# Regrouping the attention and routing steps of a fused embedding, attention and expert kernel

## The edit

The second half of the values goes to bank 6 (shared with a half of the routed rows' turning, with new waits), and TensorE does it ahead of the turning of the next rows. Router, choice, count, ranks and places of a group are all in one step, where ranks and places were a step later; TensorE's ranks come at the end of the step, and VectorE makes the places between the reciprocal and the product of the weights. GpSimd issues five sends ahead of the scales and three behind, where it was three and five. The addition of epsilon goes from GpSimd to VectorE. ScalarE's tanh of the gap moves behind the second values, and in the step after the last group behind the first weight pieces and the last routed norm.

```diff
...
         SPLIT_FIRST = 3
         BIAS_OPS = 3 * 3 + 11
         LAST_LAG = 3
+        VALUES_IN = (3, 6)
         ROUTED_AFTER = 3
-        SENT_FIRST = 3
+        SENT_FIRST = 5
 
         def pat_cols(i):
             if i < EARLY_PATCHES:
...
                 act.wait_ge(a_vm, g * 2 + (half + 1))
                 wait(act, a_om, g * 2 - 1 + half)
                 act.activation(a_v[:, 2 * half:2 * half + 2, :],
-                               bank[3][0:SEQ, :].rearrange("p (k d) -> p k d", k=2), ACT.Silu).then_inc(a_vs, 1)
+                               bank[VALUES_IN[half]][0:SEQ, :].rearrange("p (k d) -> p k d", k=2), ACT.Silu)\
+                    .then_inc(a_vs, 1)
 
             def routed_norm(g):
                 act.wait_ge(m_bias, g + 1)
...
                 if has(g + 1):
                     rows_turned(g + 1, 0)
                     rows_turned(g + 1, 1)
-                if has(g - 2):
-                    weight(g - 2)
                 if has(g):
                     act.activation(warm[:, 1:2], minus_half[0:1, 0:1], ACT.Silu)
                     gate_values(g, 1)
                 if g - 1 == GROUPS - 1:
                     for k in range(SPLIT_FIRST):
                         upper_weights(k)
-                if has(g - 1):
+                    routed_norm(g - 1)
+                if has(g - 2):
+                    weight(g - 2)
+                if has(g - 1) and has(g):
                     routed_norm(g - 1)
 
             for g in range(GROUPS + LAST_LAG):
...
                     lower_input(i + 2, 0)
                     lower_input(i + 2, 1)
 
-            def rsqrt(which, turn_):
-                mv_, rs = both_mv[:, which, :], both_rs[:, :, which]
-                pool.tensor_scalar(rs[:, 1, :], mv_[:, :, 1], EPS, None, ALU.add).then_inc(b_var, 1)
-                pool.wait_ge(b_var, turn_ + 1)
+            def rsqrt(which):
+                rs = both_rs[:, :, which]
                 return pool.tensor_tensor(rs[:, 0, :], rs[:, 1, :], minus_half[0:SEQ, which], ALU.pow)
 
             def norm_ahead(g):
                 wait(pool, a_norm, g)
                 pool.wait_ge(a_stats, g + 1)
-                rsqrt(slice(0, GB), g).then_inc(rstd_done, 1)
+                rsqrt(slice(0, GB)).then_inc(rstd_done, 1)
 
             def routed_scale(g):
                 wait(pool, m_norm, g)
                 pool.wait_ge(m_stats, g + 1)
-                rsqrt(slice(GB, 2 * GB), ROUTED_AFTER + g).then_inc(rstd_done, 1)
+                rsqrt(slice(GB, 2 * GB)).then_inc(rstd_done, 1)
 
             def both_scales(ahead, routed):
                 wait(pool, a_norm, ahead)
                 pool.wait_ge(a_stats, ahead + 1)
                 wait(pool, m_norm, routed)
                 pool.wait_ge(m_stats, routed + 1)
-                rsqrt(slice(0, 2 * GB), ahead).then_inc(rstd_done, 1)
+                rsqrt(slice(0, 2 * GB)).then_inc(rstd_done, 1)
 
             def send_rows(g, first, last):
                 if first == 0:
...
                 mm.then_inc(a_qkm, 1)
 
             def values(g, half):
-                wait(pe, a_vs, g * 2 + half)
-                pe.matmul(bank[3][0:SEQ, :], bv_ones[:, :], bv_rows[:, :], start=True, stop=False, skip_group_check=True)
+                wait(pe, a_vs, g * 2 - 1 + half)
+                to = bank[VALUES_IN[half]]
+                if half:
+                    wait(pe, m_trc, (g - 2) * 2 + 1)
+                    if g == 0:
+                        pe.wait_ge(rows_n, STEPS)
+                pe.matmul(to[0:SEQ, :], bv_ones[:, :], bv_rows[:, :], start=True, stop=False, skip_group_check=True)
                 for b in range(2 * half, 2 * half + 2):
                     for d in range(DC):
-                        mm = pe.matmul(bank[3][0:SEQ, (b % 2) * D:(b % 2 + 1) * D], a_nt[:, d, b * SEQ:(b + 1) * SEQ],
+                        mm = pe.matmul(to[0:SEQ, (b % 2) * D:(b % 2 + 1) * D], a_nt[:, d, b * SEQ:(b + 1) * SEQ],
                                        wv_s[:, d, :], start=False, stop=(d == DC - 1), skip_group_check=True)
                 mm.then_inc(a_vm, 1)
 
...
             def turn_routed(g, d):
                 pe.wait_ge(m_norm, g + 1)
                 wait(pe, m_trc, g * 2 + (d - 1))
+                if d == 0:
+                    pe.wait_ge(a_vs, min(g + 2, GROUPS) * 2)
                 if d == 1 and has(g + 2):
                     pe.wait_ge(a_trc, (g + 2) * 2 + 1)
                 for b in range(GB):
...
                     query_key(g)
                 if has(g):
                     values(g, 0)
-                if has(g - 3):
-                    ranks(g - 3)
                 if has(g - 2):
                     turn_routed(g - 2, 0)
                     turn_routed(g - 2, 1)
...
                     attended(g - 1, 1)
                 if has(g - 2):
                     router(g - 2)
+                if has(g):
+                    values(g, 1)
                 if has(g + 1):
                     turn_rows(g + 1, 0)
                     turn_rows(g + 1, 1)
-                if has(g):
-                    values(g, 1)
-                if has(g + 1):
                     bias_scores(g + 1)
+                if has(g - 2):
+                    ranks(g - 2)
 
             bias_scores(0)
             for g in range(GROUPS + LAST_LAG):
...
 
             rows_of = lambda g: h_all[:, bass.ds(g * GB, GB), :]
 
-            def norm_stats(src, st, mv_, chain, stats_sem):
+            def norm_stats(src, st, mv_, chain, stats_sem, var=None):
                 for b in range(GB):
                     v = chain.inc(dve.bn_stats(st[:, b, :], src[:, b, :]))
                 for b in range(GB):
                     chain.wait(v - GB + 1 + b)
                     i = dve.bn_aggr(mv_[:, b, :], st[:, b, :])
+                if var is not None:
+                    chain.wait(chain.inc(i))
+                    i = dve.tensor_scalar(var, mv_[:, :, 1], EPS, None, ALU.add)
                 i.then_inc(stats_sem, 1)
 
             def norm_ahead_stats(g):
                 dve.wait_ge(ld_h, g * 32 + 32)
                 wait(dve, a_bias, g)
-                norm_stats(rows_of(g), a_st, a_mv, Chain(dve, a_bn, 4, g), a_stats)
+                norm_stats(rows_of(g), a_st, a_mv, Chain(dve, a_bn, 5, g), a_stats, a_rs[:, 1, :])
 
             def norm_bias(g):
                 dve.wait_ge(rstd_done, g + 1)
...
                         dve.wait_ge(seq_stored[2 + half], 16 * len(rows_out[half]) * GROUPS // 2)
                 dve.wait_ge(a_h2, g * 2 + 2)
                 wait(dve, m_bias, g)
-                norm_stats(rows_of(g), m_st, m_mv, Chain(dve, m_bn, 4, g), m_stats)
+                norm_stats(rows_of(g), m_st, m_mv, Chain(dve, m_bn, 5, g), m_stats, m_rs[:, 1, :])
 
             def routed_bias(g):
                 dve.wait_ge(rstd_done, ROUTED_AFTER + g + 1)
...
                     norm_bias(g + 1)
                 if has(g + 2):
                     norm_ahead_stats(g + 2)
-                if has(g - 3):
-                    place_rows(g - 3)
                 if g - 2 == GROUPS - 1:
                     lower_weights(0)
                 if has(g):
...
                     routed_stats(g - 1)
                 if has(g - 2):
                     choose(g - 2)
+                    count(g - 2)
                 if has(g - 1):
                     routed_bias(g - 1)
-                if has(g - 2):
-                    count(g - 2)
                 if has(g):
                     invert(g)
+                if has(g - 2):
+                    place_rows(g - 2)
+                if has(g):
                     weigh(g)
 
             for g in range(GROUPS + LAST_LAG):
...
```

More of the change, by code:

```diff
@@ L488, in build @@
         w_upper, w_lower, f_raw, f_low = sem("w_upper"), sem("w_lower"), sem("f_raw"), sem("f_low")
-        a_bn, b_var, m_bn, m_seq = sem("a_bn"), sem("b_var"), sem("m_bn"), sem("m_seq")
+        a_bn, m_bn, m_seq = sem("a_bn"), sem("m_bn"), sem("m_seq")
         a_stats, rstd_done, a_norm = sem("a_stats"), sem("rstd_done"), sem("a_norm")
```

## The computation

```python
def attention(x):                       # x is the layer norm of h
    qk = silu(x @ wqk + bqk)
    q, k = qk * gamma[0] + beta[0], qk * gamma[1] + beta[1]
    v = silu(x @ wv + bv)
    sim = q @ k.T / 512 + rel_pos_bias
    return where(causal, 0.0, (1 + erf((sim - mu) / (std * sqrt(2)))) * 0.5) @ v   # causal: above the diagonal

def ffn(x):                             # x is the layer norm of h
    top_vals, top_idx = top_k(x @ w_router.T, 2)
    rw = softmax(top_vals)
    y = stack([(silu(x @ w_gate[e].T) * (x @ w_up[e].T)) @ w_down[e].T for e in range(8)])
    return layernorm(sum(rw[..., None] * take(y, top_idx))) * ln_gamma + ln_beta

h = h + attention(layernorm(h))
h = h + ffn(layernorm(h))
```

## Baseline

| | |
|---|---|
| time, median of 3 runs | 1065.2 us (1064.4 to 1065.85) |
| the profiled execution's own time / span of its trace | 1067.32 us / 1065.4 us |
| busy: PE / DVE / ACT / POOL | 87% / 80% / 67% / 66% |
| 515 to 565 us: PE, DVE, ACT, POOL busy | 45.92, 38.14, 40.76, 16.64 us; clock granted 1.00 |
| 565 to 612 us | 42.98, 35.56, 36.70, 33.73 us; 0.93 |
| 612 to 641 us | 22.20, 21.95, 15.78, 21.47 us; 0.88 |
| 641 to 680 us | 7.60, 23.80, 14.28, 29.57 us; 0.50 |
| chain that ended last, 470 to 760 us | the largest shares: GpSimd's sends (L1233) 8.8%, TensorE's values (L1470) 7.0% |

### Its profile

How to read it: one execution, slowest core, us unless ns; L and a number is a source line. 1 busy time by engine, 2 the same in 40 slices (tenths; PEclk the granted TensorE clock), 3 DMA queues, 4 the chain that set the end, 5 groups by cost and what they waited for, 6 DMA issues and landing times.

```text
span 1065.4 us, 22303 instructions
## 1 busy us (share of the span) xinstructions
PE 930.0 (87%) x5934; PEld 817.1 (77%) x5934; DVE 853.3 (80%) x2084; ACT 710.1 (67%) x1661; POOL 700.3 (66%) x761
## 2 busy tenths in 40 slices
PE   4979999999999999998889982399999999999900
PEld 3779999999999999998666762278887888878800
DVE  1568999999999999998677775487778777787748
ACT  1568777888788878665687855166666666666623
POOL 5537877688667776898516677456666656666646
PEclk8999999999999999999999985599999999999965
DMA  9552001000200000022158227223333333333364
GB/s 269 162 159 60 1 6 66 1 2 1 71 2 1 2 26 2 11 61 59 38 187 295 69 70 237 75 51 52 54 51 56 50 53 53 51 54 50 45 151 140
DMA packets 54769, 75.76 MB, mean 71 GB/s; under 512 B 9366, under 2 KB 46996, under 8 KB 52630
## 3 DMA queue, kind: packets, MB, share of 16 engines
q1 hardware_dynamic: 32926, 49.47, 15.4%
q0 software_dynamic: 16640, 18.53, 10.6%
q10 hardware_dynamic: 5112, 6.59, 2.3%
HBM read 45.38 MB, written 29.14 MB: 70 GB/s over the span
## 4 chain that ended last, share of the span: by engine, by line
PE 72%; DVE 7%; ACT 6%; POOL 5%; issue 4%; DMA 4%; SPq 0%; POOLq 0%; ACTq 0%; DVEq 0%
PE bank L1340 17%; PE bank L1404 9%; PE bank L1634 6%; PE bank L1643 5%; PE bank L1642 4%; PE bank L1660 3%; PE bank L1637 3%; PE bank L1662 3%; PE bank L1661 3%; PE bank L1649 3%; POOL xrows L1233 2%; DMA arena_b<-in_patches 2%; PE bank L1470 2%; PE bank L1388 2%; DVE arena_b L1807 2%
## 5 line engine op out<-in xcount | busy, mean ns | idle before, releaser
L1807 DVE SCALAR_TENSOR_TENSOR arena_b<-bank,sml,arena_b 128x304 f32<-128x304 f32 (+2 forms) x384 | 194.2, 523 | 11.5 <-ACT arena_b L810 8.3
L1340 PE MATMUL bank<-xt_hi,w_hi 128*128 128x308 f32 x512 | 161.6, 316 | 2.9 <-ACT arena_b L828 1.4
L1340 PE MATMUL bank<-x_low,w_hi 128*128 128x308 f32 x512 | 155.8, 304 | 0.0
L1340 PE MATMUL bank<-xt_hi,w_lo 128*128 128x308 f32 x512 | 155.5, 304 | 0.0
L2130 DVE TENSOR_TENSOR wd_half_a<-arena_b,wd_half_a 128x256 fp32r<-128x256 f32 x128 | 111.6, 910 | 44.1 <-ACT wd_half_c L1040 37.9
L1135 POOL TENSOR_TENSOR y_lo<-arena_b,y_hi 128x308 fp32r<-128x308 f32 x128 | 109.0, 860 | 32.3 <-ACT y_hi L834 32.1
L1270 POOL TENSOR_TENSOR wd_half_b<-arena_b,wd_half_b 128x256 fp32r<-128x256 f32 x64 | 46.9, 733 | 126.0 <-ACT wd_half_b L1040 126.0
L1141 POOL TENSOR_TENSOR u_halves<-arena_b,u_halves 128x308 fp32r<-128x308 f32 x128 | 107.1, 851 | 32.6 <-ACT arena_b L822 32.5
L1263 POOL DMA_INDIRECT yrows<-arena_a,dest_i x64 | 99.9, 1560 | 14.0 <-issue 11.0
L1340 PEld LDWEIGHTS bank<-xt_hi,w_hi 128*128 128x128 f32 x512 | 96.5, 188 | 6.8 <-DVE arena_b L1807 4.7
L1233 POOL DMA_INDIRECT xrows<-arena_b,slot_i x64 | 77.8, 1216 | 33.8 <-issue 26.6
(11 more groups left out here) (231 smaller groups left out, 2983.2 us busy)
## 6 DMA issues: line engine op xcount, KB each, us to landing
arena_b<-xrows SPq DMA_DIRECT2D x64, 129.5 KB, 2.1
wg_raw<-in_w_gate SPq DMA_DIRECT2D x4, 1024.0 KB, 7.6
yrows<-arena_b SPq DMA_DIRECT2D x1, 3648.0 KB, 20.8
h_all<-seq SPq DMA_DIRECT2D x8, 448.0 KB
w_raw<-in_w_in SPq DMA_DIRECT2D x3, 1024.0 KB, 4.9
arena_b<-in_w_down SPq DMA_DIRECT2D x3, 1024.0 KB, 9.4
wu_raw<-in_w_up SPq DMA_DIRECT2D x2, 1024.0 KB, 7.6
wu_s<-in_w_up SPq DMA_DIRECT2D x2, 1024.0 KB, 8.4
```

What stands on the lines that cost most here:

```text
L1340: mm = pe.matmul(out_, in_half(w, layer, d, slice(c * P, (c + 1) * P)), x[:, d, :], start=(k == 0), stop=(k == len(pairs) - 1))
L1807: dve.scalar_tensor_tensor(acc[:, :, back_:TXT], x[:, :, 0:TXT - back_], conv_w(s // GROUPS, c, tap), acc[:, :, back_:TXT], ALU.mult, ALU. ...
```

## Measured

Change in run time: -0.68%.

The changed kernel took 1059.34 us (median of 8 runs, 1055.9 to 1060.91), the kernel before 1066.26 us beside it (8 runs, 1064.4 to 1067.43): a ratio of 0.9932 (95% interval 0.9912 to 0.9952), 6.9 us less. The profiled execution took 1057.85 us, its span is 1056.1 us.

A forecast was written before the change was run, and what follows sets the result against it. GpSimd's nearly saturated row sends at the end of the attention stage were taken as the bound. Fewer sends 2.8 plus earlier last scale 2.4 minus slow sends 1.6 gave about 3.6 us less: 1061.6 us, range 1058.2 to 1065.2.

The forecast's parts named there:

- The end is set by GpSimd's sends: End of the attention stage: GpSimd's 64 indirect row sends, nearly saturated, set the time; experts wait for the last.
- Turning last saves 0.45 us a step: Attention steps: ScalarE copies the turning's first half while the second runs, about 0.45 us a step, 3 us over seven.
- Five sends ahead of the scale save 2.8 us: GpSimd's tail: 19 sends instead of 21 behind the last scale, 2.8 us saved if that scale isn't later.
- Places made a step earlier only keep GpSimd fed: GpSimd's first sends: they start some 2 us sooner, but this only keeps GpSimd fed.
- The product of weights behind the places costs 0.75 us at the end: VectorE, before the statistics releasing the last scale: the last product of weights waits behind the places, 0.75 us.
- Epsilon: VectorE's attention steps: the new pair of epsilon operations costs about 0.4 us a step.
- The slow sends begin earlier, and two more of them cost 1.6 us: GpSimd's tail: tables come earlier, so slow sends begin some 6 us sooner; two more of them cost 1.6 us.
- The way to a slower time: ranks hold the query product and steps get longer: TensorE's steps: ranks awaiting VectorE's count hold each step by 1 us, time about 1068 us; slower had chance 0.10.
- 2.4 us was forecast: End of the attention stage: the last scale comes about 2.4 us sooner.

## Review

### Why the prediction was right

The main cause of the gain is that the last of GpSimd's sends of routed rows, which the expert blocks wait for, ends sooner, because TensorE's new order shortens the attention steps and because fewer sends stand behind the last scale. Some 4 of the 6.9 us are shown to come from there; the other 3 us stay open. With these two undone and all the rest of the change kept, the kernel took 1062.93 us beside 1063.09 us of the kernel before (ratio 1.0005, 0.9989 to 1.002); with only the sends undone 1058.84 us, with only the order undone 1059.24 us. The whole change was not run on the chip of these runs, where the kernel before took 3.2 us less than the 1066.26 us that it took beside the change. In traces without a fall of TensorE's clock in the steps the last send ends 145.1 us after the stage's first table load with the whole change, 148.9 us in the kernel before (3.8 us later) and 149.9 us with the two undone (4.8 us later). The forecast was 1061.6 us, with a range of 1058.2 to 1065.2 us that holds the measured 1059.34 us.

- *The end is set by GpSimd's sends.* Shown: in every trace the first products of the experts start 6.8 to 6.9 us after the last send, and from that send to the end of the kernel it is 387.2 to 388.5 us in all nine traces. Between the two profiled executions the send moved from 676.89 to 668.69 us.
- *Turning last saves 0.45 us a step.* Measured 0.50 us: steps of 14.63 us became 14.13 us, and 14.63 us again with only the order put back. ScalarE's copy of the first half of the turned rows overlaps TensorE's turning of the second. Over the stage this made the last send 3.8 us earlier with three sends ahead of the scale, where 3 us was forecast. Put into the kernel before with only the second bank, the order gave half of that (1061.29 us beside 1063.09, ratio 0.9979, 0.9966 to 0.9993), so it needs other parts of the change too; which ones was not separated.
- *Five sends ahead of the scale save 2.8 us.* Right alone: with the old order the traces give 3.0 us and the runs 3.7 us. On top of the shorter steps the traces leave only 1.0 us, the runs 0.3% with a wide interval. The forecast took GpSimd as nearly saturated and made the saving depend on the last scale not coming later. With shorter steps GpSimd waits 2.0 us for the places of a group before it sends, and the last scale, ready at 634.14, has to stand behind the fifth send until 634.88.
- *Places made a step earlier only keep GpSimd fed.* Right: with the order and the sends undone they still let the first send start 3.6 us sooner, counted from the first table load, and the time was that of the kernel before.
- *The product of weights behind the places costs 0.75 us at the end.* From the keys of the last group to the statistics it was 18.5 to 19.2 us in the four traces without the regrouping and is 19.4 to 19.9 us in the five with it. That agrees in size, but no run separates the product from the other moves. Epsilon adds 0.2 us there; the forecast named it and left it out of its sum.
- *The slow sends begin earlier, and two more of them cost 1.6 us.* The step that failed most clearly. Five sends in a row took 1.9 us before and five after, and all the long sends together cost 0.2 to 0.7 us more than in the two traces of the kernel before. A send isn't slowed, it is held: in all nine traces a send that starts while VectorE subtracts a weight piece (2.28 us) ends 1.0 us after that subtraction, so one subtraction holds one send, and five of them in a row (11.1 us) hold five, wherever they begin. The Trainium skill ("GPSIMD Engine Reference", 1. Specifications) says that GpSimd's memory interfaces are shared with VectorE and that they contend when a VectorE operation has two inputs in SBUF; the trace agrees, with sends of 1.12 us outside these subtractions, mostly 1.90 us inside, and up to 3.04 us where a send starts soon after a subtraction has begun.
- *The way to a slower time: ranks hold the query product and steps get longer.* They do hold it, by some 0.5 us, but ScalarE reads it 1.6 us after its end, and the steps are shorter.

The size was low by half: 3.6 us forecast, 6.9 us measured. What was missed is the base. The kernel before varies from 1060.6 to 1069.4 us from run to run and chip to chip, and the trace that the forecast read had two steps of 16.2 us in which TensorE's clock fell to its lower level (1.2 GHz), 3.1 us in all; they were in view, as steps of different length, and were not priced. A second trace of the kernel before has none, took 1061.70 us, and the changed kernel's last send on that chip is only 3.8 us ahead of it (the whole executions 2.8 us). That this lies so near the forecast 3.6 us is luck in part, for two misses cancel: the last scale came 1.5 us sooner where 2.4 us was forecast, and the sends behind it took 2.3 us less where 2.8 - 1.6 = 1.2 us was.

The rest, some 3 us between that execution and the kernel before's median of 1065.07 us on the same chip, stays open. Two such steps would make up its size, but only one of the two traces of the kernel before shows them. Whether the changed kernel is spared is not shown either: beside each other the changed kernel ranged over 5.0 us (8 runs) and the kernel before over 3.0 us (8 runs) in the first comparison, and over 2.0 us (6 runs) and 8.4 us (17 runs) in the second. The five traces with the regrouped steps (ranks and places in the router's own step) have no half clock there, also the two with the old steps of 14.63 us, but two of the four traces without the regrouping have none either, and a trace shows one run of many. With the order and the sends undone the runs scattered as before (1060.22 to 1066.06 us). Two products that filled the wait ahead of the query product of the kernel before (0.72 us, then 0.30 us) left its time as it was (ratio 0.9998, 0.998 to 1.0017), and its runs still ranged over 5.4 us. The Trainium skill ("TensorE: Matmul & The Clock Gate", A second HAM failure mode) says that short idle gaps between groups of products can make the clock swing between its levels; no run here shows which gap does, and filling this one alone did not make the kernel faster.

### What to carry to other kernels

Where one engine copies what another produced in two halves, let the producer's last work ahead of the copy be the one that comes in halves: the order gave 0.5 us a step here. Count what is left behind the last dependency of a saturated queue, but recount it after a second change: once the steps were shorter, two sends less were worth 1 us instead of 3. Take a second trace of the kernel before when its runs scatter by more than the change is worth.

### What the runs showed of the hardware

- The same eight products take 1.98 us or 3.5 us within one run: TensorE's granted clock fell to half for some 3 us in the middle of steps whose waits were 0.8 us at most, twice in one trace of the kernel before and not at all in another.
- An indirect send of 114 rows occupies GpSimd for 1.12 us with 0.30 us to the next; one that starts while VectorE subtracts a weight piece of 128x2048 (2.28 us) ends 1.0 us after the subtraction, so it takes 1.9 to 3.0 us.
- ScalarE's tanh needed no table of its own behind Silu: in the changed kernel no table is loaded between the Silu of the second values and the tanh (0.19 us), nor directly behind it.
